# Scores in four matmuls of 256 columns, interleaved with the transposes of an attention kernel

**Trace summary.** How to read it: one execution, slowest core, us unless ns; L and a number is a source line. 1 busy time by engine, 2 the same in 40 slices (tenths; PEclk the granted TensorE clock), 3 DMA queues, 4 the chain that set the end, 5 groups by cost and what they waited for, 6 DMA issues and landing times. The chain is left out here.

```text
span 2116.7 us, 44956 instructions
## 1 busy us (share of the span) xinstructions
PE 2086.6 (99%) x14482; PEld 1135.1 (54%) x14482; DVE 1495.1 (71%) x2467; ACT 1248.2 (59%) x2199; POOL 257.3 (12%) x547
## 2 busy tenths in 40 slices
PE   8999999999999999999999999799999999999999
PEld 5455546666666666666666666444444444444444
DVE  5655549888888988888898898565454555645442
ACT  4333349988898898888889889433222232323221
POOL 1100001211211121121112112100000000000000
PEclk9999999999999999999999999899999999999999
DMA  7766574333333333433333333354333333434200
GB/s 213 202 170 168 142 219 140 104 102 123 109 103 109 121 105 103 127 103 103 113 119 103 105 124 92 113 188 143 120 124 119 123 130 103 159 106 132 79 20 20
DMA packets 261813, 259.41 MB, mean 123 GB/s; under 512 B 152272, under 2 KB 202576, under 8 KB 261712
## 3 DMA queue, kind: packets, MB, share of 16 engines
q1 hardware_dynamic: 241744, 213.62, 32.8%
q0 software_dynamic: 20032, 45.30, 7.1%
HBM read 216.20 MB, written 42.47 MB: 122 GB/s over the span
## 5 line engine op out<-in xcount | busy, mean ns | idle before, releaser
L879 DVE CUSTOM_DVE_ANT_0 biased<-ps_attend,skew 128x1024 f32<-128x1024 f32 x512 | 626.4, 1224 | 110.1 <-PE ps_attend L975 71.3
L916 ACT ACTIVATE probs<-biased,neg_max 128x1024 f32<-128x1024 f32 x512 | 588.9, 1150 | 110.5 <-DVE neg_max L879 106.0
L992 PEld LDWEIGHTS ps_attend<-exchange,probs 128*128 128x128 f32 x4096 | 479.9, 141 | 103.0 <-ACT probs_T L929 3.6
L992 PE MATMUL ps_attend<-exchange,probs 128*128 128x128 f32 x4096 | 533.2, 273 | 1.2 <-ACT probs_T L929 1.0
L1173 ACT ACTIVATE hidden<-ps_feed,b1T 128x512 f32<-128x512 f32 x128 | 88.0, 687 | 506.3 <-PE ps_feed L1345 506.2
L1345 PE MATMUL ps_feed<-xT,w_cut 128*128 128x512 f16 x1536 | 349.8, 379 | 1.4 <-DVE xT L1235 1.4
L1355 PE MATMUL ps_feed<-w_cut,h_cut 128*128 128x512 f16 x1536 | 350.9, 379 | 0.0
L955 PE MATMUL ps_attend<-probs_T,v_head 128*32 128x256 f32 x4096 | 326.2, 390 | 0.2 <-DVE o_head L868 0.2
L929 ACT COPY probs_T<-ps_attend 128x512 f32<-128x512 f32 x576 | 319.1, 565 | 1.5 <-PE ps_attend L992 1.5
L975 PE MATMUL ps_attend<-k_parts,q_parts 128*128 128x512 f16 x1024 | 311.3, 386 | 4.4 <-issue 3.7
L895 DVE COPY probs_T<-ps_attend 128x512 f32<-128x512 f32 x448 | 304.5, 680 | 2.1 <-PE ps_attend L992 2.1
(11 more groups left out here) (92 smaller groups left out, 1554.2 us busy)
## 6 DMA issues: line engine op xcount, KB each, us to landing
weights_in<-in_w SPq DMA_DIRECT2D x128, 512.0 KB, 4.2
skew<-rel_scratch SPq DMA_DIRECT2D x64, 960.0 KB, 4.8
q_parts<-q_scratch SPq DMA_DIRECT2D x128, 128.0 KB, 2.7
k_parts<-k_scratch SPq DMA_DIRECT2D x128, 128.0 KB, 2.8
c_in<-in_ctx SPq DMA_DIRECT2D x8, 1024.0 KB, 6.5
x_in<-in_x POOLq DMA_DIRECT2D x8, 1024.0 KB, 8.0
k_scratch<-qk_cut SPq DMA_DIRECT2D x32, 256.0 KB, 3.2
v_scratch<-v_out SPq DMA_DIRECT2D x32, 256.0 KB, 4.4
```

The costliest lines, as they stand in the source:

```text
L879: dve.tensor_tensor_reduce(out=biased[:, t % 4], in0=ps[:, 2 * (t % 2):2 * (t % 2) + 2].rearrange("p b k -> p (b k)"), in1=skew[:, p, at:a ...
L916: act.activation(probs[:, unit % 4], biased[:, unit % 4], ACT.Exp, bias=neg_max[:, col:col + 1], scale=-1.0, accum_out=row_sum[:, par, uni ...
L992: ins = pe.transpose(bank[:, k * P:(k + 1) * P], probs[:, (t - LAG) % 4, kt * P:(kt + 1) * P], exchange[:])
```

**Timings so far.**

| what | value |
| --- | --- |
| time, median of 3 runs | 2119.29 us (2117.79 to 2119.62) |
| profiled execution: its own time | 2118.3 us |
| its span | 2116.7 us |
| granted TensorE clock, mean | 0.995 of full |
| TensorE matmuls busy | 2086.6 us, 99% |
| TensorE weight loads busy | 1135.1 us, 54% |
| VectorE busy | 1495.1 us, 71% |
| ScalarE busy | 1248.2 us, 59% |

**Task.**

```python
query = (q @ w_q.T).reshape(batch, seq_len, H, D_K).transpose(0, 2, 1, 3)
...
scores = jnp.einsum('bhqd,bhkd->bhqk', query, key_) / jnp.sqrt(jnp.float32(D_K))
scores = scores + rel_bias.transpose(2, 0, 1)[None]
scores = jnp.where(mask, scores, -1000000000.0)
attn = jax.nn.softmax(scores, axis=-1)
x = jnp.einsum('bhqk,bhkd->bhqd', attn, value)
```

**Modification.** The two matmuls of 512 columns become four of 256 columns. Each of the four is issued right before one of the four transposes of the first half item; the semaphore for VectorE is raised by the last of them. The waits for the first item's bank and for the probabilities, which stood between the scores and the first transpose, now stand ahead of the first score piece. In the first three tiles of the first head, which have no transposes, the pieces stand together, as they do in the masked branch.

```diff
+            PIECES = 4
+            WIDE = S // PIECES
+
+            def score_piece(p, t, piece, masked):
+                slot = t % 2
+                bank = ps[:, 2 * slot + piece // 2, (piece % 2) * WIDE:(piece % 2 + 1) * WIDE]
+                keys = slice(piece * WIDE, (piece + 1) * WIDE)
+                ins = pe.matmul(bank, q_parts[:, p, t * P:(t + 1) * P], k_parts[:, p, keys],
+                                start=True, stop=not masked)
+                if masked:
+                    ins = pe.matmul(bank, exchange_b[:], penalty[:, slot, keys], start=False, stop=True)
+                if piece == PIECES - 1:
+                    ins.then_inc(scores_ready, 1)
+
             def head(i, p, masked):
                 n = i * 2 + p
                 for t in range(QT):
-                    slot = t % 2
                     if real(n):
...
                         if masked:
                             pe.wait_ge(penalty_ready, QT * n + t + 1)
-                        for k in range(S // 512):
-                            bank = ps[:, 2 * slot + k]
-                            ins = pe.matmul(bank, q_parts[:, p, t * P:(t + 1) * P],
-                                            k_parts[:, p, k * 512:(k + 1) * 512], start=True, stop=not masked)
-                            if masked:
-                                ins = pe.matmul(bank, exchange_b[:], penalty[:, slot, k * 512:(k + 1) * 512],
-                                                start=False, stop=True)
-                        ins.then_inc(scores_ready, 1)
+                        if masked or t < LAG and not real(n, 1):
+                            for piece in range(PIECES):
+                                score_piece(p, t, piece, masked)
                     for idx in range(first_item[t], PER if t == QT - 1 else first_item[t + 1]):
                         kind, _, h = items[idx]
...
                             for k in range(4):
                                 kt = 4 * h + k
+                                if h == 0 and real(n) and not masked:
+                                    score_piece(p, t, k, masked)
                                 ins = pe.transpose(bank[:, k * P:(k + 1) * P],
                                                    probs[:, (t - LAG) % 4, kt * P:(kt + 1) * P], exchange[:])
```

**Forecast.** The prediction took TensorE, never idle in attention, to set the pace. It added 35 us of waits (0.55 us a head, 64 heads) and 5 us for smaller matmuls to 2119, giving about 2157 us, range 2132 to 2185.

**After the run.** The edit cost 1.1% of the run time.

The changed kernel takes 2141.95 us (2140.25 to 2145.03, 4 runs) against 2118.54 us for the kernel before (2117.16 to 2119.62, 4 runs): a ratio of 1.0109, with a 95% interval of 1.0093 to 1.0125. It is slower by 23.4 us. The forecast was 2157 us, within 2132 to 2185.

What follows compares the result with a forecast made beforehand.

Steps and rivals of the forecast that it cites:

- Interleaving costs TensorE next to nothing, at most 5 us: TensorE in attention: two more matmuls but the same columns, at most 0.01 us more a tile, 5 us in 512.
- The rival, that a transpose's 0.11 us is its weight load: TensorE sheds up to 0.2 us a tile until VectorE limits, near 2106 us; faster by over 0.2% given 6%.
- The rows of the feed phase that the prediction used: Feed phase: eight transposes take 0.88 us, 0.11 us each, with no gap where fp16 matmuls follow.
- the scores reach VectorE 0.33 us later, and the chain behind them ends about 0.3 later: Each tile's last score piece ends near 0.94 us, not 0.60; bias, exponential and copy before tile 4 come about 0.3 later.
- 0.35 us in tile 4: TensorE, tile 4 of each head: the scores are held until ScalarE's copy in tile 3 frees the bank, 0.35 us.
- 0.05 for the values of tile 3: TensorE, tile 3: the values behind the head's output may lose 0.05 us a head.
- 0.15 us in tile 6: TensorE, tile 6, after the spread item: the same tie as in tile 4, put at 0.15 us a head.

**Why the prediction of a slower kernel was right, and its size too large.**

The measured outcome is 23.4 us slower (2118.5 to 2142.0 us), where 38 were forecast (2119 to 2157). The terms of the forecast, 2119 + 35 + 5, add up to 2159, not to the 2157 that stands behind them.

**The main cause** is the meeting of two moves in one tile of each head. VectorE learns of a tile's scores 0.33 us later, because the last of four pieces comes only after three transposes, so the chain bias, exponential, copy ends that much later. And TensorE asks for the first transpose's bank ahead of the scores, 0.44 us earlier than before. In tile 4 that bank is the one which ScalarE copies out in tile 3. In the changed kernel the scores start 0.62 us after that copy starts, so the copy that began at 1014.13 us on the trace's time before freed its bank near 1014.75; it was asked for at 1015.17, a margin of 0.42 us. The wait moved 0.44 us up and the copy came 0.32 later: 0.44 + 0.32 - 0.42 = 0.34 us, and TensorE, which had no pause in a head before, now stands still for 0.35 us in a head. Of the 0.35 us, 0.12 fall just ahead, before the values of tile 3, and 0.23 before the scores of tile 4. The runs show it from both sides. With two score matmuls of 512 columns as before and only the waits moved ahead the kernel took 2120.5 us. With only the signal to VectorE late it took 2126.8, with both, and no interleaving at all, 2142.2: the whole loss. And the changed kernel with tile 4 alone in the old order took 2125.0.

**"Interleaving costs TensorE next to nothing, at most 5 us": right.** Four score matmuls of 256 columns standing together gave 2117.2 us beside 2118.2, a ratio of 0.9995 (0.9986 to 1.0005), and lengthened a head by 0.04 us, 2.7 us in all. The Trainium skill, page "TensorE: Matmul & The Clock Gate", section "Back-to-back issue gap", gives, for a matmul by itself at full clock, a fixed 2.5 ns on top of its columns; by that, as an estimate, two more in a tile would be 5 ns. The trace agrees: 0.04 us a head is 5 ns a tile. That alternating them with transposes costs nothing either is shown by the spacing of 0.11 us in the changed kernel, and by the 2142.2 us, the same time as the changed kernel's, of the run that has the late signal and the early waits but no alternation.

**The rival, that a transpose's 0.11 us is its weight load, which a score piece would hide (2106 us): wrong.** In the changed kernel pieces and transposes start 0.11 us apart each, so a pair takes 0.22 us, the sum of both: a score piece hid nothing of a transpose. The rows of the feed phase that the prediction used, eight transposes in 0.88 us with no gap to the matmuls behind them, could not decide it: a transpose paced by its weight load would also start every 0.11 us. Nor does the floor of 2106 us fit the profile. The prediction counted VectorE as busy for 15.8 of 16.05 us a head, but its measured busy time in the attention, 268.82 of 300 us, is 14.4 us a head.

**That the scores reach VectorE 0.33 us later, and the chain behind them ends about 0.3 later: right, 0.32 measured.** The copies of tile 3 moved from 0.01 us ahead of the sums item to 0.31 us behind it.

**"0.35 us in tile 4": right as a total, but the sum counted one delay twice.** The forecast, for each head, was 0.35 for tile 4, 0.05 for the values of tile 3, and 0.15 for tile 6. Measured: 0.23 us before the scores of tile 4 and 0.12 before the values of tile 3. The two follow each other on one engine. The scores cannot start before the copy is done, at 1015.93 + 0.62 = 1016.55 us on the trace's time; without the first wait TensorE would have come to them at 1016.20 and waited all of the 0.35 us there. They share the 0.35 us instead of adding to it. This is worked out from the rows; no run takes the first wait away alone. The kernel with only the signal late has the first wait alone, and is 8.6 us slower (2126.8 us).

**"0.15 us in tile 6": the mis-sized term.** The forecast gave tile 6 the same tie as tile 4, behind the spread item, and put it at 0.15 us without rows. The stretch from tile 5's scores to tile 6's grew by 0.02 us. The tie is there, and ScalarE's first copy of tile 5 is also 0.32 us later (it starts 1.27 us behind tile 5's scores before, 1.59 in the changed kernel), but tile 6 had more room. Before, that copy began at 1017.98, so by the same 0.62 us its bank was free near 1018.60, and the scores of tile 6 began at 1018.90: 0.30 us to spare even ahead of the scores, where tile 4 lacked 0.02. Most of that room comes from the spread item: with it the stretch takes 2.19 us, and 1.98 without. 0.32 - 0.30 = 0.02 us is what came, to the 0.01 us of the rows. Of the 0.20 us a head in the two terms, 0.05 and 0.15, only 0.02 came: 0.18 x 64 = 11.5 of the 17 us between the forecast's terms and the measurement. The smaller matmuls cost 2.7 us in place of 5, 1.3 us came back at the hand-off to the feed phase, where the granted clock differed, and the rest, about 2 us, is the difference between the profiled executions and the medians (24.9 and 23.4 us) and the start from 2119 in place of 2118.5.

**What to carry to other kernels.**

When work is interleaved on an in-order engine, two things move that no busy time shows: the moment at which the last piece tells the next engine, and the place of every wait that has to be passed before the first piece. Follow the longest loop through the other engines once round, and compare its arrival with the new place of its wait: here the bank of one tile had a margin of only 0.42 us. The earlier wait alone, 0.44 us, passed it by 0.02 (2120.5 us); the later copy alone, 0.32 us, fitted in, and cost time only at another wait (2126.8); both together did not fit (2142.2). Do it for every place with such a tie: the tile behind the spread item had 0.74 us and lost next to nothing. And where waits follow each other on one engine, take the latest arrival and not the sum of the waits, as the 0.12 and 0.23 us here make up one delay of 0.35.

**What the runs showed of the hardware that was not expected.**

With the waits put between the first score piece and the first transpose, the piece behind that transpose started 0.16 us after it, where the spacing is 0.11 in the stream without waits. Moving the waits from ahead of the first piece to behind it so gave back only 0.07 of 0.11 us a head. Why is not separated by any run here.

The hand-off from the attention to the feed phase took 39.8 us in the kernel before, 38.5 in the changed one, 35.9 with four pieces together and 36.0 with tile 4 in the old order, though no instruction of it was changed. The traces show where: the same matmuls ran at a different granted clock, and its two levels are 1.0 (2.4 GHz) and 0.5 (1.2 GHz). The 48 matmuls of the output projection and the first 36 of the first feed layer behind it, in the kernel before:

```profile
1340.06 1.78 PE L1321 MATMUL ps_feed<-woT,o_in 128*128 128x512 f16 x5 [2.37 <-PEq L707]
1342.60 11.81 PE L1321 MATMUL ps_feed<-woT,o_in 128*128 128x512 f16 x43 [0.77 <-issue]
...
1365.16 7.94 PE L1345 MATMUL ps_feed<-xT,w_cut 128*128 128x512 f16 x36 [1.40 <-DVE xT L1235]
```

and in the changed kernel:

```profile
1366.60 10.52 PE L1331 MATMUL ps_feed<-woT,o_in 128*128 128x512 f16 x48 [2.67 <-PEq L707]
...
1387.87 10.09 PE L1355 MATMUL ps_feed<-xT,w_cut 128*128 128x512 f16 x36 [1.40 <-DVE xT L1245]
```

Before, the projection took 14.35 us at a mean granted clock of 0.76 and the first layer 7.94 at 1.00. In the changed kernel the projection took 10.52 us at 1.00 and the first layer 10.09 at 0.78. That is 3.8 us less and 2.2 more; with a start 0.3 us later (2.67 us of idle time ahead in place of 2.37) it makes up the 1.3 us. With four pieces together, and with tile 4 in the old order, both ran at 1.00 (10.52 and 7.94 us), which is the 3.8 to 3.9 us by which those hand-offs are shorter than the one before. TensorE had been idle for over 2 us before the projection in all four. Why the clock fell in the projection in one kernel's execution, in the first layer in another's and in neither in two more stays open. It is why the kernel with four pieces together is not slower though its heads are longer, and it means that single microseconds between these kernels are not to be read as their own.
